# A recurrent two-layer kernel: a new prologue, one product in eight moved from VectorE to GpSimd, D's diagonals loaded for each unit

**Trace summary.** One profiled execution on the slowest core, in us unless ns is written; L12 is line 12 of the kernel. 1 busy time (PEld: TensorE's weight loads), 2 busy tenths in 40 slices (PEclk: granted clock), 3 DMA queues, 4 the chain that ended last, 5 costly groups with the idle time before them and its releaser, 6 DMA issues. The chain is left out here.

```text
span 2215.3 us, 24879 instructions
## 1 busy us (share of the span) xinstructions
PE 1832.1 (83%) x6578; PEld 876.5 (40%) x6578; DVE 2003.5 (90%) x1995; ACT 1408.3 (64%) x2167; POOL 1503.1 (68%) x1190
## 2 busy tenths in 40 slices
PE   5697768889797888889797888978897898866896
PEld 2344323434343344434344344433433344332475
DVE  0899999999999989998999989999999999999756
ACT  3666658657675766757686676767677576756431
POOL 0668787867777667776777677776777677676600
PEclk9899979999999999989999999999999999987899
DMA  3324233433335242343434233352324323143352
GB/s 116 82 60 115 59 99 76 147 83 107 100 81 161 56 141 63 105 144 91 118 87 146 71 119 88 80 172 72 113 67 137 110 63 96 30 131 93 114 182 96
DMA packets 110792, 225.47 MB, mean 102 GB/s; under 512 B 10478, under 2 KB 30702, under 8 KB 108860
## 3 DMA queue, kind: packets, MB, share of 16 engines
q1 hardware_dynamic: 110652, 223.87, 35.3%
HBM read 131.03 MB, written 25.69 MB: 71 GB/s over the span
## 5 line engine op out<-in xcount | busy, mean ns | idle before, releaser
L1414 DVE TENSOR_TENSOR_SCAN ring<-PA,carry,bx 128x512 f32<-128x512 f32 x1024 | 1258.6, 1271 | 90.0 <-ACT PA L1310 78.5
L1740 POOL TENSOR_TENSOR ring<-ring,crep 128x1024 f32<-128x1024 f32 x512 | 1208.3, 2360 | 40.9
L1310 ACT ACTIVATE PA<-dx,acol 128x512 f32<-128x512 f32 x1024 | 690.4, 687 | 493.0 <-DVE ring L1414 446.7
L1402 DVE TENSOR_TENSOR bx<-UX,brep 128x1024 f32<-128x1024 f32 x512 | 617.2, 1208 | 56.0 <-PE UX L904 55.9
L1737 POOL COPY carry<-ring 128x2 f32<-128x2 f32 x512 | 108.0, 211 | 416.0 <-DVE ring L1414 404.5
L904 PE MATMUL UX<-u,sel 128*128 128x512 f32 x512 | 283.3, 638 | 59.8 <-POOL u L1728 39.5
L916 PE MATMUL PY<-ring,gather 128*32 128x512 f32 x2048 | 270.5, 650 | 61.7 <-POOL ring L1740 61.7
L811 PE MATMUL PD<-xc,cdiag 128*128 128x512 f32 x512 | 245.5, 615 | 32.9 <-ACT xc L1212 29.0
L822 PE MATMUL PD<-w,hid 128*128 128x256 f32 x704 | 185.0, 402 | 0.0
L904 PEld LDWEIGHTS UX<-u,sel 128*128 128x128 f32 x512 | 95.1, 200 | 200.9 <-issue 158.3
L811 PE MATMUL PD<-xT,w 128*128 128x512 f32 x352 | 164.6, 603 | 9.8 <-ACT hid L1234 4.9
(11 more groups left out here) (147 smaller groups left out, 1715.8 us busy)
## 6 DMA issues: line engine op xcount, KB each, us to landing
dx<-delta SPq DMA_DIRECT2D x256, 256.0 KB, 3.7
brep<-bc_d SPq DMA_DIRECT2D x64, 256.0 KB, 3.2
crep<-bc_d SPq DMA_DIRECT2D x64, 256.0 KB, 3.1
cdiag<-in_cdiag SPq DMA_DIRECT2D x14, 1024.0 KB, 6.6
p<-in_L_attn_x SPq DMA_DIRECT2D x16, 512.0 KB, 6.7
w<-in_h1w SPq DMA_DIRECT2D x16, 512.0 KB, 5.0
w<-in_h2w SPq DMA_DIRECT2D x16, 512.0 KB, 6.3
winx<-in_winT SPq DMA_DIRECT2D x14, 512.0 KB, 4.8
```

The costliest lines, as they stand in the source:

```text
L1310: act.activation(PA[:, g % 3, :], dx[:, k % 3, :], ACT.Exp, scale=acol[:, layer(s), i:i + 1]).then_inc(S["a_ok"], 1)
L1402: dve.tensor_tensor(bx[:, pair % 3], UX[:, k % 2, :].unsqueeze(1).broadcast_to([P, 2, TC]), brep[:, h:h + 2, :], ALU.mult).then_inc(S["bx_ ...
L1414: dve.tensor_tensor_scan(ring[:, g % RING, :], PA[:, g % 3, :], bx[:, g // 2 % 3, g % 2, :], carry[:, layer(s), i:i + 1], ALU.mult, ALU.ad ...
L1740: pool.tensor_tensor(ring[:, g:g + 2, :], ring[:, g:g + 2, :], crep[:, h:h + 2, :], ALU.mult).then_inc(S["mul"], 1)
```

**Old kernel.**

- median of 3 runs: 2219.49 us (2219.03 to 2221.04)
- the profiled execution, its own time: 2217.13 us
- its span: 2215.3 us
- VectorE (DVE) busy: 2003.5 us, 90%
- TensorE (PE) busy: 1832.1 us, 83%
- GpSimd (POOL) busy: 1503.1 us, 68%
- ScalarE (ACT) busy: 1408.3 us, 64%
- granted TensorE clock, mean: 0.924

**Reference program.**

```python
def mamba_block(x):
    xn = x * rsqrt(mean(x * x) + EPS) * norm_w
    xc, z = split(xn @ Win.T)
    xc = silu(causal_depthwise_conv(xc, width=4) + conv_b)
    dt, B, C = split(xc @ Wx.T, [64, 80])
    delta = softplus(dt @ Wdt.T + bdt)
    a = exp(delta[..., None] * A)
    bx = (delta * xc)[..., None] * B[:, :, None, :]     # u = delta * xc
    h = scan(h = a * h + bx, along the sequence)
    y = sum(h * C, over the 16 states) + D * xc
    return (y * silu(z)) @ Wout.T
x = layernorm(L0_attn_x); for both blocks: x = x + mamba_block(x)
s, g = x, silu(expert 1 of the layer norm)
x = L0_attn_x + s * g
x = x + rnn_tanh(layernorm(x)) * silu(gelu_experts(layernorm(x)))
```

**Modification.** Of the 32 bx of a unit, the four whose pair number leaves 3 when divided by 8 are made by GpSimd, after it has weighed the pair three before. It can't use UX: its u comes from uw, a tile in SBUF that a transfer fills by repeating 32 rows of u four times. The widening transfers of delta are issued earlier at a unit's start. D's diagonals are held for one block and loaded again when the block changes.

The prologue puts the scaled rows of the projection first and moves the other turn (trn) behind the rest. Three of the four convolution tiles are computed by VectorE, with multiply and add, silu is applied by tile, and VectorE makes the first delta and the first u. The diff, cut:

```diff
 XCB = 8
...
 EPILOGUE = ([("out", NU - 1, h) for h in range(2)] + [("h2b", NCH - 2, 1)] + [("tr2", NCH - 1, d) for d in range(DT)]
             + [("wi", NCH - 1, m) for m in range(DT)] + [("h1", NCH - 1, m) for m in range(MH)])
 ORDER = PROLOGUE + [name for s in range(NU) for name, _, _ in slot_jobs(s)] + EPILOGUE
@@ -250,6 +251,15 @@
...
+    return sum(p % 8 in POOL_BX for p in range(n))
+
+
+def vec_pairs(n):
+    return n - pool_pairs(n)
+
+
 def layer_loads(unit):
...
             u = sb(st, "u", [P, 2, TC])
+            uw = sb(st, "uw", [P, TC])
...
                 sp.wait_ge(bc_out, 16 * (s + 1))
-                wait(sp, "bx_ok", NP * s - 1 + h)
+                wait(sp, "bx_ok", vec_pairs(NP * s - 1 + h))
+                wait(sp, "bx_pool", pool_pairs(NP * s - 1 + h))
...
+            def load_ddiag(unit):
+                wait(sp, "dd_ok", ET * unit)
+                sp.dma_start(ddiag[:], a["ddiag"][layer(unit)]).then_inc(ddiag_in, 16)
+
+            def widen_for_pool(e):
+                wait(sp, "u_ok", e + 1)
+                wait(sp, "bx_pool", e)
+                q = POOL_BX[0] // 2
+                sp.dma_start(uw[:], u[CH * q:CH * q + CH, e % 2, :].unsqueeze(1).broadcast_to([CH, SG, TC])).then_inc(uw_in, 16)
...
             load_x(0)
             for dst, name in ((ident, "ident"), (vecT, "vecT")):
                 sp.dma_start(dst[:], a[name]).then_inc(w_in[0], 16)
+            sp.dma_start(acol[:], a["acol"]).then_inc(acol_in, 16)
             load_winx(0)
+            load_wx(0)
+            load_wdt(0)
             load_cdiag(0)
-            load_wx(0)
-            sp.dma_start(acol[:], a["acol"]).then_inc(acol_in, 16)
-            load_wdt(0)
-            for dst, name in ((sel, "sel"), (gather, "gather"), (ddiag, "ddiag"), (wiT, "wiT")):
+            for dst, name in ((sel, "sel"), (gather, "gather"), (wiT, "wiT")):
                 sp.dma_start(dst[:], a[name]).then_inc(w_in[1], 16)
+            load_ddiag(0)
...
             store_bc(0)
             for h in range(2):
                 load_b(0, h)
+                widen_delta(h)
             for h in range(2):
                 load_c(0, h)
-            widen_delta(0)
-            widen_delta(1)
+            widen_delta(2)
+            widen_for_pool(0)
             for s in range(NU):
                 upto = pace(beside(s))
                 for ct in range(NCT):
                     upto(4 * ct + 3)
-                    if NCT * s + ct + 2 < NCT * NU:
+                    if ct and NCT * s + ct + 2 < NCT * NU:
                         widen_delta(NCT * s + ct + 2)
+                    if ct in (3, 7, 11):
+                        widen_for_pool(ET * s + ct // 4 + 1)
                 if s + 1 < NU:
                     for h in range(2):
                         load_b(s + 1, h)
+                    widen_delta(NCT * (s + 1) + 2)
                     for h in range(2):
                         load_c(s + 1, h)
+                    widen_for_pool(ET * (s + 1))
+                if changes(s + 1):
+                    load_ddiag(s + 1)
...
                 wait(pe, "u_ok", ET * s + et + 1)
-                wait(pe, "bx_ok", 2 * (k - 1))
+                wait(pe, "bx_ok", vec_pairs(2 * (k - 1)))
+                wait(pe, "bx_pool", pool_pairs(2 * (k - 1)))
                 pe.matmul(UX[:, k % 2, :], sel[:, q, :], u[:, et % 2, :], start=True, stop=True).then_inc(S["ux_ok"], 1)
 
             def keep_skip(e):
-                l, et = layer(e // ET), e % ET
+                et = e % ET
                 wait(pe, "gate", e)
-                pe.matmul(PY[:], ddiag[:, l, et, :], xc[:, xslot(e // ET, et), :], start=True, stop=True).then_inc(S["dd_ok"], 1)
+                pe.wait_ge(ddiag_in, 16 * layer_loads(e // ET))
+                pe.matmul(PY[:], ddiag[:, et, :], xc[:, xslot(e // ET, et), :], start=True, stop=True).then_inc(S["dd_ok"], 1)
...
-            for name in PROLOGUE:
-                straight(job(-1, name))
-            pe.wait_ge(w_in[1], 16 * 4)
+            banks = [open_job(("trr", 0, d)) for d in range(DT)]
+            for t in range(NT):
+                wait(pe, "ln1_ok", t + 1)
+                for d in range(DT):
+                    mm = pe.transpose(banks[d][:, t * P:(t + 1) * P], p2[:, t, d * P:(d + 1) * P], ident[:])
+                    if t == NT - 1:
+                        close(mm, ("trr", 0, d))
+            for m in range(ET):
+                straight(job(-1, ("x", 0, m)))
+            straight(job(-1, ("cv", 0, ET - 1)))
+            pe.wait_ge(wx_in, 16)
+            bank = open_job(("dbc", 0))
+            for k in range(ET):
+                if k < ET - 1:
+                    pe.wait_ge(xc_first, k + 1)
+                else:
+                    job_taken(pe, ("cv", 0, ET - 1))
+                mm = pe.matmul(bank[0:RDBC], wxT[:, k, :], xc[:, xslot(0, k), :], start=(k == 0), stop=(k == ET - 1))
+            close(mm, ("dbc", 0))
+            for m in range(2):
+                straight(job(-1, ("dl", 0, m)))
+            straight(job(-1, ("trn", 0, 0)))
+            pe.wait_ge(w_in[1], 16 * 3)
             widen_u(0)
             widen_u(1)
+            straight(job(-1, ("trn", 0, 1)))
...
-            straight(ln1_apply(0, 0))
+            wait(act, "ln1_nb", 1)
+            scale_rows(p2, p3, sm[:, 5, :], sm[:, 7, :], "ln1_ok")
+            wait(act, "ln1_nb", 2)
+            scale_rows(xn[:, 0], p3, sm[:, 1, :], sm[:, 6, :], "ln1_ok")
             act.wait_ge(w_in[0], 16 * 2)
-            for name in PROLOGUE:
-                evict(name)
-                if name == ("trr", 0, DT - 1):
-                    act.wait_ge(acol_in, 16)
-                    act.activation(acol[:].rearrange("p l q -> p (l q)"), acol[:].rearrange("p l q -> p (l q)"), ACT.Exp).then_inc(S["acol_ok"], 1)
-                if name == ("cv", 0, ET - 1):
-                    silu_x(0)
+            for d in range(DT):
+                evict(("trr", 0, d))
+            act.wait_ge(acol_in, 16)
+            act.activation(acol[:].rearrange("p l q -> p (l q)"), acol[:].rearrange("p l q -> p (l q)"), ACT.Exp).then_inc(S["acol_ok"], 1)
+
+            def first_silu(m):
+                own = xc[:, xslot(0, m), :]
+                act.wait_ge(conv_ok, KC * (m + 1))
+                act.activation(own, own, ACT.Silu).then_inc(xc_first, 1)
+
+            evict(("x", 0, 0))
+            load_set(SILU)
+            evict(("x", 0, 1))
+            first_silu(0)
+            evict(("x", 0, 2))
+            evict(("x", 0, 3))
+            for m in (1, 2):
+                first_silu(m)
+            name = ("cv", 0, ET - 1)
+            ins = act.activation(xc[:, xslot(0, ET - 1), :], bank_of(name), ACT.Silu, bias=vec("conv_b", ET - 1))
+            take(ins, name)
+            keep_raw(0)
+            load_set(EXP_LN)
+            evict(("dbc", 0))
+            for m in range(2):
+                evict(("dl", 0, m))
+            for d in range(DT):
+                evict(("trn", 0, d))
...
                 s, p = divmod(pair, NP)
                 k = pair // 2
+                if p % 8 in POOL_BX:
+                    return
...
                 old = g - RING
                 wait(dve, "a_ok", g + 1)
-                wait(dve, "bx_ok", g // 2 + 1)
+                if g // 2 % 8 in POOL_BX:
+                    wait(dve, "bx_pool", pool_pairs(g // 2 + 1))
+                else:
+                    wait(dve, "bx_ok", vec_pairs(g // 2 + 1))
...
+            dve.wait_ge(w_in[0], 16 * 2)
+            for m in range(ET - 1):
+                job_taken(dve, ("x", 0, m))
+                own = xc[:, xslot(0, m), :]
+                dve.tensor_scalar(own, xc0[:, m, 0:TC], vec("conv_w", KC * m), vec("conv_b", m), ALU.mult, ALU.add).then_inc(conv_ok, 1)
+                for k in range(1, KC):
+                    dve.wait_ge(conv_ok, KC * m + k)
+                    dve.scalar_tensor_tensor(out=own, in0=xc0[:, m, k:k + TC], scalar=vec("conv_w", KC * m + k), in1=own, op0=ALU.mult,
+                                             op1=ALU.add).then_inc(conv_ok, 1)
...
+            wait(dve, "relu_ok", 1)
+            wait(dve, "log_ok", 1)
+            dve.tensor_tensor(delta[:, 0, :], delta[:, 0, :], soft[:, 0, :], ALU.add).then_inc(S["delta_ok"], 1)
+            wait(dve, "delta_ok", 1)
+            job_taken(dve, ("cv", 0, ET - 1))
+            dve.tensor_tensor(u[:, 0, :], delta[:, 0, :], xc[:, xslot(0, 0), :], ALU.mult).then_inc(S["u_ok"], 1)
...
+            def bx_pair(pair):
+
+                s, p = divmod(pair, NP)
+                pool.wait_ge(uw_in, 16 * (pair // 8 + 1))
+                wait(pool, "scan", 2 * pair - 4)
+                h = 2 * (p % 2)
+                pool.tensor_tensor(bx[:, pair % 3], uw[:].unsqueeze(1).broadcast_to([P, 2, TC]), brep[:, h:h + 2, :],
+                                   ALU.mult).then_inc(S["bx_pool"], 1)
...
-            add_log(0)
-            make_u(0)
+            wait(pool, "u_ok", 1)
             add_log(1)
...
```

(47 more changed lines are left out.)

**After the run.** The kernel now needs 1.4% less time.

The changed kernel took 2187.6 us (median of 4 runs, 2184.2 to 2188.6) where the kernel before took 2219.3 us beside it: 0.9855 of its time, 95% interval 0.9838 to 0.9872. That is 31.7 us faster; 69 had been forecast.

What follows compares the result with a forecast made beforehand. The prediction took VectorE to set the pace in the units. From 2219.5 us it subtracted 50 for the moved products and 19 for the prologue, giving 2150 us, range 2126 to 2177.

Steps and rivals of the forecast that it cites:

- GpSimd's bx gains two thirds of 77 us, 50: In the units: 64 of 512 bx leave VectorE, 64 x 1.208 = 77 us; two thirds, 50 us, counted as gain.
- TensorE's tightness: In the units: TensorE, at 111 of 130 us with jobs pinned to steps, gets tight where the plan is full.
- GpSimd slows VectorE by sharing memory: Rival in the units: each of 64 places loses about 1.5 us instead of gaining 1.2; near 2297 us; slower 0.03.
- The room on GpSimd: Per unit: 9.4 us more, about 101 to 111 of some 125 us busy, so GpSimd has room.
- The prologue, 19 us: Before the first scan: 14 us of convolution and silu fall away, projection about 3 us earlier, some 2 more; 19 in all.
- The earlier transfers: In the prologue: with the first delta and u on VectorE, earlier transfers give some 2 us.
- The reload of the diagonals "costs nothing": The reload of the diagonals has some sixteen steps of slack and costs nothing.

**Why the prediction was wrong.**

**The outcome.** The kernel became 31.7 us faster, from 2219.3 to 2187.6 us, where 69 had been forecast, and none of that comes from the products moved to GpSimd. With all bx put back on VectorE and the rest of the change kept, the kernel took 2183.4 us, 4.2 us less. What made it faster is the prologue (the first scan starts at 45.4 instead of 63.5 us) and one transfer: the widening of delta's tile 2 is now issued before most of the unit's other transfers. With that transfer alone put back (all bx on VectorE) the kernel took 2209.5 us, 26 us more. The forecast missed by 38 us: the moved products lost 3 to 4 us instead of gaining 50, and it was luck that this transfer, not counted inside the units, made up for some 16 of that.

**"GpSimd's bx gains two thirds of 77 us, 50": the step that failed.** The first half held: 64 products left VectorE, each took GpSimd 2.365 us, and neither kind became slower. What failed is the step from busy time to path. With the products on VectorE, the stretch from first to last scan held 92.2 us of idle time of VectorE; with them on GpSimd, 141.4 us: 49.2 us came back as waits. Another part came back as longer instructions, so that busy time fell by 46.2 us only. Together the stretch was 3.0 us longer. What the runs showed in place of the 50 us is a loss of 3 to 4.

**The waits.** Of the 49.2 us, 42.1 are waits of scans for ScalarE's exp. ScalarE stops making exp for a burst: a table load, silu and a table load. In one unit, with all bx on VectorE, the table load starts at 1084.81 us and the next exp ends at 1090.02; meanwhile VectorE runs two bx and two scans and idles 0.28 us. With the product moved, the same 5.2 us pass from 1088.70, VectorE has one bx and two scans, and it idles 1.50 us. First with all bx on VectorE, then with the product moved:

```profile
1085.10 1.20 DVE L1487 TENSOR_TENSOR bx<-UX,brep 128x1024 f32<-128x1024 f32 x1
1086.21 2.45 DVE L1502 TENSOR_TENSOR_SCAN ring<-PA,carry,bx 128x512 f32<-128x512 f32 x2
1088.58 1.20 DVE L1487 TENSOR_TENSOR bx<-UX,brep 128x1024 f32<-128x1024 f32 x1
1090.05 1.28 DVE L1502 TENSOR_TENSOR_SCAN ring<-PA,carry,bx 128x512 f32<-128x512 f32 x1 [0.28 <-ACT PA L1369]
```
```profile
1088.36 1.23 DVE L1485 TENSOR_TENSOR bx<-UX,brep 128x1024 f32<-128x1024 f32 x1 [0.66 <-PE UX L936]
1089.99 2.46 DVE L1500 TENSOR_TENSOR_SCAN ring<-PA,carry,bx 128x512 f32<-128x512 f32 x2 [0.41 <-PE PY L949]
1093.95 1.28 DVE L1500 TENSOR_TENSOR_SCAN ring<-PA,carry,bx 128x512 f32<-128x512 f32 x1 [1.50 <-ACT PA L1367]
```

This is the place before step 20 of a unit. In 14 of the 16 units the wait there is about 1.4 us instead of 0.28, nearly all that the removed bx had saved. Three buffers of exp let ScalarE run only three scans ahead, so a removed bx near a burst turns into a wait. The prediction named this and took a third of 77 us for this and TensorE's tightness together; it is 49 us. With silu and gelu cut to one column the waits before step 20 were gone and moving the products gained 6.0 us. The extra waits for exp were then 7.8 us instead of 42.1, but those for TensorE's sums over the states, which free the ring of scan results, were 17.6 instead of 7.7, and 26.3 us of extra idle time were left: shorter bursts remove about half, and waits for the ring come in their place. With GpSimd making another of the eight pairs the kernel took 2178.9 us, 4.5 less than with all bx on VectorE, and idle time stayed at 140.9 us: the waits moved to later bursts. So of the 77 us taken from VectorE one place lost about 4 us and the other gained 4.5; the bursts and the ring limit the units nearly as much as VectorE does.

**"GpSimd slows VectorE by sharing memory": taken for the unlikely case, and it happened, smaller.** With the products moved, GpSimd's work runs at other times, and its products, mostly the old weighing ones, run beside instructions of VectorE that then end only with them: a 128x4 tensor_scalar grew from 0.17 to 1.79 us on average. It wasn't 1.5 us at each of 64 places: scans and bx, which read one large operand from PSUM, kept their times, and about 23 us of growth is left, nearly all in layer norm and residual instructions. With GpSimd's 64 products cut to one column the kernel took 2169.7 us, 17.9 us less than the changed one; in the profiled executions VectorE's busy time was 14.2 us less and its idle time 6.8. The Trainium skill, Perfetto Trace Analysis, section "Optimizing Scalar/DVE Operations", warns that offloading between these two engines may not help because they share a port. The runs agree in part: the growth is real, and the waits beside it are larger.

**The room on GpSimd: right in the mean.** It was busy 1635.6 of the 2017.1 us from the first scan to the last, and its products kept their time. But the growth of VectorE's waits for the ring's sums, from 7.7 to 25.3 us in the runs with short bursts, says that a mean share doesn't show whether each sum is ready when a faster VectorE asks for it.

**The prologue, 19 us: the sum held, one of its steps didn't.** 18.1 us were measured. One convolution tile of 3.67 us stayed on TensorE instead of four in 13.9 us, and silu's gap of 4.06 us went, as said: 14.4 us. The projection did start earlier, by 3.6 us, but it took 9.87 us instead of 7.11, and the convolution began at 26.18 instead of 26.02 us: nothing of that arrived. In its place came 2.6 us that weren't counted. In the kernel before, the product behind silu's gap ran at a granted clock of 0.50 (1.2 GHz) for its first 5 us, after TensorE had idled 4.06 us, and took 6.17 us; in the changed kernel TensorE didn't idle there, the clock was 1.00 (2.4 GHz) and the product took 3.60.

**The earlier transfers: missed.** They were counted only with some 2 us in the prologue. Inside the units the old order made exp wait for delta's tile 2 at step 8 of every second unit, 3.15 us in one of them with 1.22 us of idle time of VectorE, and 10.6 us of its idle time in all units. The new place is worth 26 us once the diagonals are reloaded too, and the whole stretch from first to last scan shrank by 16.3 us with it (all bx on VectorE) against the kernel before. The page before hides this: the wait is booked as a scan waiting for ScalarE's exp.

**The reload of the diagonals "costs nothing": wrong in part, by the traces.** It comes in time for its own use, but stands in one queue ahead of the unit's stores. With the old place of delta's transfer the stretch from first to last scan was 8 us longer than that of before (idle time before step 8 was 19.5 us instead of 10.6), and this reload is the only transfer added in that run. It wasn't tried alone, so the cause of these 8 us is not shown.

**What to carry to other kernels.**

Before work is moved off the busiest engine, go through each place it is taken from and ask which wait ends just after it: work that covers another engine's burst is nearly free where it is, and an engine at 90% can have two others right behind it. Ask also which of the giving engine's instructions the receiving engine's work, old and new, will then run beside, and where a change has several parts, don't credit the gain to the part it is named after until that part has been undone alone.

**What was not expected of the hardware.**

A VectorE instruction on a tile of 128x4 that needs about 0.17 us took 2.34 us when a product of GpSimd on 128x1024 had started 0.04 us before it, and ended within 0.03 us of that product's end. The trace books this as busy time of VectorE, not as a wait. Such instructions waited in the kernel before as well: seven of another kind (scalar_tensor_tensor, 128x4) took 2.19 us each, each started 0.17 us after a product of GpSimd. GpSimd's product took 2365 ns on average with its first operand repeated by a zero stride and 2367 ns with two plain ones.
